# A vision block on one core: all steps written out, and four pieces of work moved in the engines' orders

**Profiler page.** The page is one execution under the profiler, slowest core; times in us unless marked ns, Lnnn a source line. Parts: engine busy times, 40 slices in busy tenths (PEclk is TensorE's granted clock), DMA queues, the critical chain, the costliest instruction groups (busy, mean ns, idle before and its releaser), DMA issues.

```text
span 2054.8 us, 50082 instructions
## 1 busy us (share of the span) xinstructions
PE 1813.6 (88%) x16884; PEld 1583.5 (77%) x16884; DVE 1253.7 (61%) x3943; ACT 894.7 (44%) x2113; POOL 887.8 (43%) x2318
## 2 busy tenths in 40 slices
PE   7999479999898989989898989898989899899987
PEld 7999367878787877878777878787878788777875
DVE  7311346667566656767576757676775567677653
ACT  0000145555354545545454545454544445455542
POOL 2000145555345444545354545454544444455451
PEclk9999679988888888999899989998998879999996
DMA  7777122112121111112121212121211211122110
GB/s 293 248 250 264 50 56 55 49 52 55 38 55 46 49 44 47 54 50 60 38 61 50 55 52 59 47 58 50 55 50 46 55 46 49 44 59 57 50 28 10
DMA packets 149125, 145.32 MB, mean 71 GB/s; under 512 B 19857, under 2 KB 143761, under 8 KB 144529
## 3 DMA queue, kind: packets, MB, share of 16 engines
q1 hardware_dynamic: 134736, 132.40, 21.9%
q10 hardware_dynamic: 14144, 9.64, 1.5%
HBM read 64.00 MB, written 19.27 MB: 41 GB/s over the span
## 4 chain that ended last, share of the span: by engine, by line
issue 31%; PE 24%; POOL 22%; ACT 5%; DVE 5%; POOLq 1%; SPq 1%; DMA 0%; DVEq 0%; ACTq 0%
PE Z L782 8%; POOL probs L673 6%; PE W L782 5%; PE X L782 4%; POOL rstd L654 3%; PE W L855 3%; ACT xn L1114 2%; POOL hr L695 2%; POOL shift L657 2%; POOL h L702 2%; PE W L778 2%; ACT parts L1111 2%; PE Y L782 2%; ACT probs L1128 2%; PE W L931 1%
## 5 line engine op out<-in xcount | busy, mean ns | idle before, releaser
L1128 ACT ACTIVATE probs<-Y 98x490 f32<-98x490 f32 (+1 forms) x512 | 245.8, 532 | 283.1 <-PE Y L782 280.0
L1296 DVE TENSOR_REDUCE mxb<-X 98x5 f32<-98x490 f32 (+1 forms) x512 | 291.9, 612 | 105.2 <-PE X L782 95.6
L654 POOL TENSOR_TENSOR rstd<-vare,mhalf 98x2 f32<-98x2 f32 x128 | 89.8, 701 | 377.9 <-DVE vare L1279 372.0
L673 POOL TENSOR_SCALAR_AFFINE_SELECT probs<-probs 98x294 f32<-98x294 f32 x512 | 217.3, 448 | 0.0
L782 PE MATMUL Y<-qstack,kstack 99*98 99x196 bf16 (+1 forms) x1536 | 162.8, 248 | 48.9 <-ACT fprobs L1120 48.9
L1330 DVE TENSOR_SCALAR conv_t<-fq,convs 64x196 f32<-64x196 f32 x64 | 38.7, 605 | 264.0 <-ACT fq L1114 264.0
L738 POOL TENSOR_TENSOR fnegative<-nought,fmx 98x6 f32<-98x6 f32 x64 | 13.3, 207 | 431.3 <-DVE fmx L1358 431.3
L782 PEld LDWEIGHTS Y<-qstack,kstack 99*98 99x98 bf16 x1536 | 133.1, 140 | 61.6 <-ACT fprobs L1120 59.0
L782 PE MATMUL Z<-xn2T,tables 128*128 128x196 f32 (+1 forms) x768 | 176.3, 412 | 0.2 <-ACT xn2T L1111 0.2
L670 POOL TENSOR_TENSOR hold<-mhalf 98x1 f32<-98x1 f32 x320 | 90.6, 283 | 191.4 <-ACT probs L1128 185.6
L782 PE MATMUL Z<-xnT,tables 128*96 128x196 f32 (+1 forms) x1024 | 171.1, 358 | 0.7 <-ACT xnT L1111 0.7
(11 more groups left out here) (157 smaller groups left out, 4078.1 us busy)
## 6 DMA issues: line engine op xcount, KB each, us to landing
qstack<-parts SPq DMA_DIRECT2D x384, 73.5 KB, 2.7
kstack<-parts SPq DMA_DIRECT2D x384, 73.5 KB, 2.7
xts<-xt SPq DMA_DIRECT2D x24, 1152.0 KB, 5.5
ha<-h_tokens SPq DMA_DIRECT2D x64, 147.0 KB
hr<-h_tokens SPq DMA_DIRECT2D x64, 147.0 KB
out<-res SPq DMA_DIRECT2D x64, 147.0 KB
h_tokens<-hos ACTq DMA_DIRECT2D x96, 96.0 KB, 3.7
xts<-xe SPq DMA_DIRECT2D x8, 1152.0 KB, 5.4
```

The costliest lines, as they stand in the source:

```text
L654: o.mark(nc.gpsimd.tensor_tensor(r[:, :], var[:, :], mhalf[:, :], ALU.pow))
L673: nc.gpsimd.affine_select(out=own_blocks, in_=own_blocks, compare_op=ALU.is_ge, fill=0.0, base=0, pattern=[[0, E], [1, TB]], channel_multi ...
L1128: nc.scalar.activation(probs[:, g, bank, 0:USED[bank]], Y[0:TB, bank, 0:USED[bank]], ACT.Exp).then_inc(sem["cexp"], 1)
L1296: nc.vector.tensor_reduce(mxb[:, g, 5 * bank:5 * bank + blocks], X[0:TB, bank, 0:blocks * TB].rearrange("p (n j) -> p n j", n=blocks), AX_ ...
```

**Starting point.**

- time, median of 3 runs: 2063.84 us (2044.25 to 2077.14)
- time of the profiled execution: 2056.5 us
- its span: 2054.8 us
- mean granted clock of TensorE, share of full speed: 0.901
- TensorE busy (matmul): 1813.6 us, 88%
- VectorE busy: 1253.7 us, 61%
- ScalarE busy: 894.7 us, 44%
- GpSimd busy: 887.8 us, 43%
- instructions in the profile: 50082

**Task.**

```python
h = tok(x)                                   # shifted copies of the patches @ W + b, 192 wide
h = h + attn(layernorm(h))                   # 12 heads of 16, causal, relative positions
h = h + ffn(layernorm(h))                    # 3 experts of 64

# attn
q, k, v = split(x @ w_attn + b_attn)
scores = einsum(q * scale, k) + einsum(q * scale, rel)          # causal mask
y = softmax(scores) @ v;  return y @ w_proj + b_proj

# ffn
gate = softmax(relu(x @ Wg1 + bg1) @ Wg2 + bg2);  top_w = softmax(top 2 of gate)
# per expert: q, k, v of x; expert 0: q through a convolution of width 3 along the tokens;
# expert 1: four global keys more; causal softmax(q k) @ v, weighted by top_w
return combined @ Wp + bp
```

**Modification.** The function `steps` no longer makes a loop: all 68 steps are written out, and every semaphore target is a constant. In the lists of the engines, `qk_sums` goes behind `residual_first` and `norm_second_stats`, `qk_rests` behind `gate_last` (VectorE); `highs` behind `exp_f` and `apply_second`, `mids` behind the copy of `xn2T` (ScalarE); `lows` behind `split_b` (GpSimd); and the first score group of stage C goes ahead of that of stage B (TensorE).

```diff
-def steps(eng):
-    for i in range(PRE):
-        for u in range(QUAD):
-            yield Step(i, u)
-    with eng.Fori(PRE, TURNS - 1) as i:
-        for u in range(QUAD):
-            yield Step(i, u)
-    for u in range(QUAD + LAST):
-        yield Step(TURNS - 1 + u // QUAD, u % QUAD)
+def steps():
+    for n in range(IMAGES + LAST):
+        yield Step(n // QUAD, n % QUAD)
...
 # GpSimd
-                    if full[A]:
-                        lows(st)
                     if full[C]:
                         causal_c(st, 2)
                     if full[B]:
                         split_b(st)
+                    if full[A]:
+                        lows(st)
                     if full[C]:
                         causal_c(st, 3)
...
 # TensorE
+                    if full[C]:
+                        c_group(st, 0)
                     if full[B]:
                         b_group(st, 0)
-                    if full[C]:
-                        c_group(st, 0)
...
 # ScalarE
                     if full[A]:
-                        highs(st)
                         values_a(st)
                     if full[F]:
                         exp_f(st)
                     if full[DE]:
                         apply_second(st)
+                    if full[A]:
+                        highs(st)
                     if full[C]:
                         exp_c(st, 2)
+                    if full[DE]:
+                        turned_in(st, DE, W[:, 0], "xn2T_ps", "xn2T_ready", xn2T)
                     if full[A]:
                         mids(st)
-                    if full[DE]:
-                        turned_in(st, DE, W[:, 0], "xn2T_ps", "xn2T_ready", xn2T)
...
 # VectorE
+                    if full[DE]:
+                        residual_first(st)
+                        norm_second_stats(st)
                     if full[A]:
                         qk_sums(st)
-                    if full[DE]:
-                        residual_first(st)
-                        norm_second_stats(st)
                     if full[B]:
                         max_b(st, 2)
+                    if full[F]:
+                        gate_last(st)
                     if full[A]:
                         qk_rests(st)
-                    if full[F]:
-                        gate_last(st)
```

More of the change, by code:

```diff
@@ L86 @@
 QUAD = 4
-PRE = 2
 TURNS = IMAGES // QUAD
@@ L125, in active @@
     def active(self, stage):
-        return not isinstance(self.i, int) or 0 <= QUAD * self.i + self.u - stage < IMAGES
+        return 0 <= self.image(stage) < IMAGES
     def image(self, stage):
@@ L144, in wait @@
         n = self.image(stage + back)
-        if isinstance(n, int) and (n < 0 or n >= IMAGES):
+        if not 0 <= n < IMAGES:
             return
@@ L155, in wait_bank @@
             n = self.image(stage + back)
-            if not isinstance(n, int) or 0 <= n < IMAGES:
+            if 0 <= n < IMAGES:
                 eng.wait_ge(sem[counter], n * COUNTS[counter] + count)
                 return
-def steps(eng):
-    for i in range(PRE):
-        for u in range(QUAD):
-            yield Step(i, u)
-    with eng.Fori(PRE, TURNS - 1) as i:
-        for u in range(QUAD):
-            yield Step(i, u)
-    for u in range(QUAD + LAST):
-        yield Step(TURNS - 1 + u // QUAD, u % QUAD)
+def steps():
+    for n in range(IMAGES + LAST):
+        yield Step(n // QUAD, n % QUAD)
 class Order:
@@ L627, in _ @@
                 load_h(Step(0, -1))
-                for st in steps(sp):
+                for st in steps():
                     if st.active(NEXT):
@@ L683, in lows @@
                     n = st.image(A + 2)
-                    if not isinstance(n, int) or n >= 0:
+                    if n >= 0:
                         pool.wait_ge(stack_in[st.slot(A + 2, QUAD)], st.turn(A + 2) * 192 + 192)
@@ L743, in _ @@
                 deviation_first(Step(0, -1))
-                for st in steps(pool):
+                for st in steps():
                     full = {stage: st.active(stage) for stage in (NEXT, A, B, C, DE, F)}
@@ L1038, in e2 @@
                     mm.then_inc(sem["fmT_ps"], 1)
-                for st in steps(pe):
+                for st in steps():
                     full = {stage: st.active(stage) for stage in (A, B, C, DE, F)}
@@ L1217, in _ @@
                 apply_first(Step(0, -1))
-                for st in steps(act):
+                for st in steps():
                     full = {stage: st.active(stage) for stage in (NEXT, A, B, C, DE, F)}
@@ L1471, in _ @@
                 norm_first_stats(Step(0, -1))
-                for st in steps(dve):
+                for st in steps():
                     full = {stage: st.active(stage) for stage in (NEXT, A, B, C, DE, F)}
@@ L1485, in _ @@
                         gate_top(st)
-                    if full[A]:
-                        qk_sums(st)
                     if full[DE]:
@@ L1490, in _ @@
                         norm_second_stats(st)
+                    if full[A]:
+                        qk_sums(st)
                     if full[B]:
                         max_b(st, 2)
+                    if full[F]:
+                        gate_last(st)
                     if full[A]:
                         qk_rests(st)
-                    if full[F]:
-                        gate_last(st)
                     if full[B]:
```

**Predicted.** TensorE was taken to bound the kernel; 2063.84 us less 80 (loop's turn), 42 (waits) and 48 (fewer clock falls) gave 1894, so about 1890 us, 8 times in 10 between 1825 and 1970.

**Effect.** Run time went down by 11.0%.

The changed kernel took 1857.63 us (median of 4 runs, 1832.85 to 1890.90) against 2068.11 us (2044.25 to 2077.14): the ratio is 0.8902, with a 95% interval of 0.8802 to 0.9002.

A forecast was written before the change was run, and what follows sets the result against it.

The forecast's parts named there:

- TensorE's short waits bound the steps and cost twice: TensorE, over 52 loop steps: busy 1303.30 of 1450.40 us; a step takes 24.20 us at full clock, 28.00 where it falls.
- its 80 us: TensorE at the loop's turn: written-out steps at 26.35 us in place of 27.9 save about 80 us over 52 steps.
- the second xn (the second norm's output) would come sooner: VectorE: with the query sum behind the second statistics, xn2 comes 0.4 to 0.9 us sooner; TensorE's wait was 30.4 us.
- the experts' exponentials no longer queue behind the high parts on ScalarE: ScalarE: exponentials no longer stand behind the high parts; TensorE's wait for them was 43.0 us.
- 42 had been reckoned: TensorE's waits, from the new order: 0.7 us off each of some 60 steps, 42 us.
- 48 us for fewer falls of the clock: TensorE's matmuls: fewer falls of the clock save about 0.8 us a step more, 48 us.
- the slower rival: Low parts land late for the next step's first scores; 30 us a step, near 2180 us; slower by over 2%: 0.02.

**Why the prediction was right, and what in it was mis-sized.**

**The main cause.** The kernel went from 2068.11 to 1857.63 us because TensorE, which bounds it, is no longer left idle in the places behind which its clock mostly fell, and because part of its idle time is gone outright. Between one execution before (2056.5 us) and one of the changed kernel in which the clock didn't fall (1833.88 us), 60 steps of the pipeline are 226 us shorter (1661.0 to 1434.9 us): 72 us of it are idle time on TensorE (164.6 to 92.8 us), and 154 us are the same matmuls running faster (1496.3 to 1342.1 us busy), at a mean granted clock of 1.00 in place of 0.91. Two parts of the change bring about half each: with the steps written out and the order of the work as before the kernel took 1955.99 us, and with the loop kept and the new order 1960.11 us.

**That TensorE's short waits bound the steps and cost twice, by themselves and by slower matmuls behind some of them: right,** and shown by filling. With the new order on all engines but VectorE the kernel took 2005.30 us; one unread matmul in each of two 0.4 us waits of a step brought it to 1874.00 us. Work was added and 131 us were gone, since the matmuls behind the waits ran at full clock. These two ran on different chips, but the kernel before was no quicker on the second (2093.25 against 2082.60 us). The Trainium skill tells of this in "TensorE: Matmul & The Clock Gate", section "A second HAM failure mode: psum-queue depth-cycling", of a kernel in which "the PE micro-idles between MM groups frequently enough that HAM oscillates" (HAM being that page's name for the monitor that sets the clock). The traces agree: in the written-out kernels the falls begin behind two or three waits of 0.27 to 1.20 us that stand close together.

**That the loop's turn goes when the steps are written out: right, and worth more than its 80 us.** The kernel before waited 59.9 us at issue in 24 pieces, at the first matmuls of a turn; written out, none of it is left, and 60 steps took 105 us less, 38 us of idle time and 66 us in faster matmuls. The sum took its written-out pace, 26.35 us, from four steps; 60 of them averaged 25.9. What the sequencer does in those 5 us a turn was not tried.

**That the second xn (the second norm's output) would come sooner and its wait go: right, but the reason given was the smaller part.** The prediction put it down to VectorE's query sums, which stood ahead of the second statistics. In the 60 steps, written out, that wait is 69.8 us with all lists in the old order, 24.6 us with VectorE's list alone in the old order, and gone in the changed kernel: so VectorE's order took away 24.6 us of it and the other lists 45. What the traces show there is that GpSimd's last operation for the second xn took 0.97 us in place of 0.20 in 58 of 60 steps, each time that it started while VectorE was at its query rests; in the changed kernel the rests start 2 us behind it and it takes 0.20 us in every step. 58 times 0.77 us is 45 us, an estimate that fits the wait; ScalarE's list alone was not tried.

**That the experts' exponentials no longer queue behind the high parts on ScalarE: right.** With the steps written out and the old lists, ScalarE did the high parts, a copy and these exponentials without a pause; in the changed kernel it is idle for 0.82 us ahead of them. TensorE's wait for them fell from 0.7 to 0.4 us a step.

**Not foreseen was the new wait of 0.9 us for the row maxima.** The query sums, out of the way of the statistics, now stand right ahead of these maxima: the wait is 52.4 us in 60 steps of the changed kernel, and 16.5 us with VectorE's list put back. So the order took 33 us of idle time away (126.2 to 92.8 us, both written out) where 42 had been reckoned.

**The step that was mis-sized: 48 us for fewer falls of the clock.** No row stood behind it; it was set at about the size of the waits. The new order alone brought 88 us of faster matmuls (1429.9 to 1342.1 us busy with all steps written out), and with what the loop's turn had cost in clock, part of which the sum had in its 80 us, it was 154 us in all. So the likeliest time, 1890 us, stood nearer to the executions in which a part of the steps still falls (1890.90 us, 17 of 60 steps at about 27.2 us) than to those in which none does (1833.88 us, 60 steps of 23.9 us). The clock's share doesn't go by the sum of the waits: with VectorE's list put back TensorE was idle for 81.8 us in 60 steps, less than the changed kernel's 92.8, and yet 51 of the steps fell and the kernel took 2005.30 us. By the prediction's own terms the two orders differ by the wait for the second xn, 24.6 us, and about as much again for the clock; they lie 170 us apart. So that the chosen order keeps the clock up in most steps is in part luck.

Two smaller figures don't come out of the rows: the other engines' lowest share of a step is 57% in the step of 24.20 us (13.70 us) and 49% in that of 28.00 us, not 54, and the slower rival's sum is 2190 us, not 2180. Nothing else hangs on them.

**The rival for a slower kernel,** the low parts of q and k landing too late for the next step's first scores, did not come: neither a DMA nor GpSimd's low parts are among TensorE's waits in the 60 steps of the changed kernel.

**Open** is what sets whether the clock falls behind a given wait. The changed kernel's waits of 0.41 and 0.88 us were followed by a fall in some steps and by none in most; three waits of 0.41, 0.27 and 0.42 us within 2.2 us, in the kernel with VectorE's old list, were followed by one in 51 of 60 steps. That idle time there is needed for a fall is shown by the filling, after which TensorE idled as long in all (84.3 against 81.8 us in 60 steps), in waits 6 us and more apart, at a mean clock of 1.00; which pattern suffices is not shown.

**What to carry to other kernels.**

Where one engine bounds a pipeline and its granted clock is under 1.0, read the clock step by step before costing a wait: in this change 72 us of idle time less went with 154 us of faster matmuls, because the matmuls behind some waits had run at half clock. The place of a wait can count for more than its length. Where a wait can't be moved, a matmul that nobody reads in its place is a cheap test of what the clock costs (here 73 us with all lists old and 131 us with VectorE's alone), and with nothing better to put there it is a gain. Judge moves in several engines' lists together: with the steps written out, VectorE's list alone in its old order was slower (2005.30 us) than all lists in their old order (1955.99 us). Where a result comes late, look also at how long the operations ahead of it ran: 0.77 us of the second xn's delay lay in one GpSimd operation that takes 0.20 us alone and took 0.97 us beside a VectorE one.

**What the runs showed of the hardware.**

- The clock fell behind waits of under a microsecond (0.41 and 0.87 us), and went to one half: six matmuls took 2.08 us to the next group's start behind a fall, and 1.06 us without. The two levels, 1.2 and 2.4 GHz, are those that the Trainium skill names in "TensorE: Matmul & The Clock Gate", section "What's actually happening", and the factor of 1.96 agrees.
- One turn of a loop of four steps, some 1000 matmuls and their weight loads long, cost TensorE two waits of 2.64 and 2.83 us at issue and 12.5 us in all (10.5 us in the mean of 12 turns), while its other steps were as quick as written-out ones, 23.85 to 23.94 us against 23.9: semaphore targets worked out in registers cost nothing that can be seen.
- A GpSimd operation on 98 x 2 elements took 0.20 us alone and 0.97 us when it started 0.03 to 0.07 us behind the start of a VectorE operation that subtracts one 96 x 784 tile from another (0.96 us), and then ended within 0.06 us of it; started 0.04 to 0.08 us ahead of it, in the kernel before, it took 0.20 us.
- Written out, the changed kernel moved less by the larger of its two instruction queues, not more: 2.15 MB against 2.56 MB.
